# A different static order of the same instructions on the four engines of a 12-block transformer kernel

### What is the reference?

```
for layer in L0, L1, L2, L3:
    h = layernorm(x) * (1 + scale(cond)) + shift(cond)
    x = x + attention(q(h), k(h), v(h))            # L0, L2: head size 64 (L0 with rope); L1, L3: head size 8
    h = layernorm(x) * ... ; x = x + attention(q(h), k(ctx), v(ctx))
    h = layernorm(x) * ... ; x = x + W2 @ act(W1 @ h)
```

### Which lines change?

The scheduler's costs and rules change, and with them the orders. Whether a VectorE step meets GpSimd's step on the port is now judged from the instruction of the step that needs it (`port_from_on`), GpSimd is also made to wait for VectorE, two GpSimd steps give the port back before their end, and the engine that is placed next is chosen by the start of that instruction. `gb` may be placed one block earlier, three costs differ, and the `NUDGE` table is another one with more entries (its first stretch is shown; the other 23 differ likewise). The code that emits the instructions is untouched.

```diff
--- before.py
+++ after.py
@@ -44,8 +44,8 @@
 
 WAIT = {PE: 0.323, DVE: 0.128, ACTE: 0.142, POOL: 0.118}
 SECOND_WAIT = 0.062
-TABLE_LOAD = 1.283
-PORT_SWITCH = 0.04
+TABLE_LOAD = 1.42
+PORT_EARLY = {DVE: 0.17, POOL: 0.09}
 
 
 WINDOW, PHASE, IDLE_BELOW, BUSY_FROM, HALVED = 3.413, 0.9, 0.4, 0.8, 1.95
@@ -129,126 +129,147 @@
 CLASS = {PE: 0, DVE: 1, POOL: 1, ACTE: 2}
 NUDGE = {
     0: {
-      (0, 0): (3, 45, -40), (0, 1): (-95, 61, 0), (0, 2): (92, -164, -28), (0, 3): (-52, 72, -192), (0, 4): (0, 84, 0),
-      (0, 5): (0, -27, 0), (1, 0): (-28, 53, 0), (1, 1): (-33, -23, 124), (1, 3): (66, 29, 0), (4, 0): (-6, -85, 0),
-      (9, 0): (72, 79, 0)},
+      (0, 0): (-26, 200, -8), (0, 1): (-6, -51, 8), (0, 2): (127, 44, 144), (0, 3): (17, 142, -9), (0, 4): (106, -57, 0),
+      (0, 5): (71, -52, 0), (1, 0): (-38, -18, 0), (1, 1): (-33, -23, 124), (1, 2): (-45, -74, 12), (1, 3): (66, 29, 0),
+      (4, 0): (-177, -101, 0), (9, 0): (-8, -73, 0)},
...
@@ -275,7 +296,7 @@
     if b == 0:
         add(POOL, "xb", 0.418, (DVE, "stats"))
     elif b == L3_CROSS:
-        add(POOL, "gb", 0.424, (DVE, "sum", L3_SELF - 1, s), (DVE, "G", L3_SELF, 0))
+        add(POOL, "gb", 0.424, (DVE, "sum", L3_SELF - 2, s), (DVE, "G", L3_SELF, 0))
         add(POOL, "xb", 0.418, (POOL, "gb"), *before)
     elif OUT_ROW[b] is not None:
         add(POOL, "xb", 0.418, *before)
@@ -363,8 +384,8 @@
 
     for g in range(4):
         add(DVE, f"max{g}", 0.597, (PE, "S0" if k != "flat" else f"S{g // 2 * 2}"))
-        add(ACTE, f"exp{g}", 1.26, (DVE, f"max{g}"))
-        add(DVE, f"rcp{g}", 0.084, (ACTE, f"exp{g}"), empties=f"S{g}")
+        add(ACTE, f"exp{g}", 1.278, (DVE, f"max{g}"))
+        add(DVE, f"rcp{g}", 0.09, (ACTE, f"exp{g}"), empties=f"S{g}")
         add(POOL, f"prob{g}", 1.0, (DVE, f"rcp{g}"))
         add(PE, f"PT{g}", 0.437, (POOL, f"prob{g}"), fills=(f"PT{g}",))
         add(DVE, f"PT{g}", 0.6, (PE, f"PT{g}"), empties=f"PT{g}")
@@ -456,10 +477,19 @@
     return 0.0 if old == new else LEAVE[old] + ENTER["turned" if is_transpose(key) else new]
 
 
-def waits_for_port(key):
-
-    return key[0] == DVE and (key[1] in ("norm", "squares", "factors", "heads", "keys")
-                             or key[1] == "sum" and key[2] >= L3_SELF) or key[1][:4] == "prob" or key[1] in (*SUMS, "xb")
+def port_from_on(key):
+
+    _, step, b, _ = key
+    if step == "norm" and b == 0 or step == "sum" and b >= L3_SELF:
+        return 0.21, 0.0
+    if step in ("norm", "heads") or step[:4] == "prob":
+        return 0.0, 0.0
+    return (0.0, 0.13) if step in ("squares", "factors", "keys", "xb", *SUMS) else None
+
+
+def freed_before_end(key):
+
+    return {"power": 0.12, "inverse": 0.6}.get(key[1], 0.0)
 
 
 def kind_of(key):
@@ -529,7 +559,7 @@
     keep = {key: KEEP.get(kind_of(key)[:2], {}).get(key[2], 0) for key in cost}
     tiling = {key: tiling_of(key) for key in cost}
     table_for = {key: table_of(key) for key in cost}
-    port = {key: waits_for_port(key) for key in cost}
+    port = {key: port_from_on(key) for key in cost}
     ahead = {key: AHEAD.get(KIND[key[2]]) if key[0] == PE and key[1][0] == "S" else None for key in cost}
     turning = {key: KIND[key[2]] == "rope" and key[0] == DVE and key[1] in ("Q0", "Q1", "K0", "K1") for key in cost}
 
@@ -539,7 +569,7 @@
     vacant = {i: 0.0 for i in range(BANKS)}
     emptied = {i: None for i in range(BANKS)}
     end, bank_of, table, array = {}, {}, "exp", "whole"
-    pool_from = pool_to = 0.0
+    pool_from = pool_to = port_from = port_to = 0.0
     turned = []
     clock = Clock()
     left = {key: len(after[key]) for key in cost}
@@ -575,8 +605,10 @@
         elif e == ACTE and table_for[key] not in (None, table):
             able += TABLE_LOAD
         start = max(able, t, arrival(key))
-        if port[key] and e == DVE and pool_from <= start - 0.06 < pool_to:
-            start = pool_to + PORT_SWITCH
+        if e == DVE and port[key] and pool_from < start + port[key][0] < pool_to - PORT_EARLY[DVE]:
+            start = pool_to - PORT_EARLY[DVE] - port[key][0] + port[key][1]
+        elif e == POOL and port_from <= start < port_to - PORT_EARLY[POOL]:
+            start = port_to - PORT_EARLY[POOL]
         return start, waits
 
     for key in cost:
@@ -606,9 +638,11 @@
                 score = (start + dislike - LEAN[e] * rank[key], -rank[key], index[key])
                 if best is None or score < best[0]:
                     best = (score, key, start, open_[:n], e, waits)
-            if best is not None and (choice is None or best[2] < choice[2]):
-                choice = best
-        _, key, start, banks, e, waits = choice
+            if best is not None:
+                best += (best[2] + (port[best[1]][0] if e == DVE and port[best[1]] else 0.0),)
+                if choice is None or best[-1] < choice[-1]:
+                    choice = best
+        _, key, start, banks, e, waits, _ = choice
         for taker in cost_on[key]:
             ready[taker].remove(key)
         placed[key] = e
@@ -621,7 +655,9 @@
         array = tiling[key] if e == PE else array
         table = table_for[key] or table
         if e == POOL:
-            pool_from, pool_to = start, free[e]
+            pool_from, pool_to = start, free[e] - freed_before_end(key)
+        elif e == DVE and port[key]:
+            port_from, port_to = start + port[key][0], free[e]
         if turning[key]:
             turned.append((POOL, "R" + key[1], *key[2:]))
         for unit, i in zip(fills[key], banks):
```

### What did one profiled run look like?

The page is one execution under the profiler, slowest core; times in us unless marked ns, Lnnn a source line. Parts: engine busy times, 40 slices in busy tenths (PEclk is TensorE's granted clock), DMA queues, the critical chain, the costliest instruction groups (busy, mean ns, idle before and its releaser), DMA issues.

```text
span 1443.3 us, 40587 instructions
## 1 busy us (share of the span) xinstructions
PE 1382.3 (96%) x15146; PEld 1162.5 (81%) x15146; DVE 1295.3 (90%) x3547; ACT 1093.2 (76%) x4945; POOL 899.8 (62%) x1017
## 2 busy tenths in 40 slices
PE   6999999999989999999999999999999999999987
PEld 5888878888876888888788887778787888878865
DVE  7898999987999998898998999998989998988898
ACT  1668888866877888788885876757888977886766
POOL 4667667644776676556566575785776654665564
PEclk9999999999999999999999999999999999999999
DMA  9400000000000000000000000000000000000000
GB/s 295 134 2 2 2 2 7 2 2 17 9 2 8 14 2 2 2 7 2 7 2 22 9 3 20 6 4 8 2 2 2 2 2 9 11 2 7 13 7 7
DMA packets 17557, 23.81 MB, mean 16 GB/s; under 512 B 4672, under 2 KB 13904, under 8 KB 17360
## 3 DMA queue, kind: packets, MB, share of 16 engines
q1 hardware_dynamic: 15664, 17.49, 4.0%
q10 hardware_dynamic: 1696, 3.72, 0.7%
HBM read 20.13 MB, written 1.07 MB: 15 GB/s over the span
## 4 chain that ended last, share of the span: by engine, by line
PE 59%; DVE 27%; ACT 8%; POOL 4%; issue 1%; ACTq 0%; DMA 0%; SPq 0%; DVEq 0%
PE ps L978 11%; PE ps L1102 10%; DVE negmax L1499 6%; PE ps L1143 6%; PE ps L1129 6%; PE ps L994 5%; ACT E L1192 5%; PE ps L1065 3%; PE ps L1004 3%; PE ps L1092 3%; PE ps L1116 3%; PE ps L1079 3%; PE ps L1154 2%; DVE E L1664 2%; POOL E L1333 2%; DVE E L1567 2%
## 5 line engine op out<-in xcount | busy, mean ns | idle before, releaser
L1192 ACT ACTIVATE E<-ps,negmax 128x128 f32<-128x128 f32 x2048 | 678.4, 494 | 63.7 <-DVE negmax L1499 62.8
L1340 POOL TENSOR_TENSOR E<-E,rinv 128x512 f32<-128x512 f32 x482 | 501.1, 1050 | 280.4 <-DVE rinv L1508 278.9
L1192 ACT ACTIVATION_READ_ACCUMULATOR E<-ps,negmax 128x1 f32 x2048 | 555.5, 304 | 0.0
L1499 DVE TENSOR_REDUCE negmax<-ps 128x4 f32<-128x512 f32 x512 | 326.8, 680 | 29.7 <-PE ps L1065 14.7
L1102 PE MATMUL ps<-consts,E 128*128 128x128 f32 x2048 | 287.0, 277 | 10.7 <-POOL E L1340 7.1
L1102 PEld LDWEIGHTS ps<-consts,E 128*128 128x128 f32 x2048 | 229.9, 142 | 60.4 <-POOL E L1340 30.8
L1230 ACT ACTIVATE E<-ps 128x512 f32<-128x512 f32 x262 | 164.7, 655 | 97.9 <-PE ps L1102 96.9
L1333 POOL TENSOR_TENSOR E<-E,prod 128x512 f32<-128x512 f32 x124 | 160.9, 1308 | 40.3 <-DVE prod L1570 35.1
L1664 DVE COPY E<-ps 128x512 f32<-128x512 f32 x250 | 167.0, 679 | 7.7 <-PE ps L1102 6.6
L1279 POOL TENSOR_TENSOR rstd<-ve,consts 128x1 f32<-128x1 f32 (+1 forms) x192 | 111.8, 584 | 57.6 <-DVE ve L1452 55.9
L1129 PE MATMUL ps<-E,VV 128*64 128x128 f32 x2048 | 130.6, 277 | 1.4 <-ACT E L1230 0.9
(11 more groups left out here) (155 smaller groups left out, 2720.4 us busy)
## 6 DMA issues: line engine op xcount, KB each, us to landing
VV<-all_gates SPq DMA_DIRECT2D x16, 192.0 KB, 3.0
w_f<-res_f SPq DMA_DIRECT2D x6, 256.0 KB, 9.8
w_cq<-res_cq SPq DMA_DIRECT2D x2, 512.0 KB, 9.9
w_co<-res_co SPq DMA_DIRECT2D x2, 512.0 KB, 13.2
w_f<-res_f SPq DMA_DIRECT2D x2, 512.0 KB, 8.4
out_x<-X SPq DMA_DIRECT2D x16, 64.0 KB, 1.5
E<-in_x SPq DMA_DIRECT2D x15, 64.0 KB, 1.9
w_ck<-res_ck SPq DMA_DIRECT2D x2, 384.0 KB, 11.1
```

The lines of the kernel that those rows point to most:

```text
L1192: last = nc.scalar.activation(E[p][:, h, :], bank(u, j * N, (j + 1) * N), ACT.Exp, bias=negmax[p][:, h:h + 1], accum_out=bank(u, j * N, j ...
L1340: tt(e, e, rinv[p][:, T4 * g:T4 * g + T4].unsqueeze(2).broadcast_to([N, T4, N]), ALU.mult).then_inc(done[POOL], 1)
L1499: nc.vector.tensor_reduce(negmax[p][:, T4 * g:T4 * g + T4], bank(u).rearrange("p (h m) -> p h m", h=T4), AX, ALU.max, negate=True).then_in ...
```

### How long did it take before?

| | |
|---|---|
| time, median of 3 runs | 1442.89 us (1442.88 to 1444.26) |
| profiled execution, time | 1445.14 us |
| profiled execution, span in the trace | 1443.3 us |
| TensorE (PE) busy | 1382.3 us |
| ScalarE (ACT) busy | 1093.2 us |
| GpSimd (POOL) busy | 899.8 us |
| TensorE granted clock, mean | 0.994 of full speed |
| longest wait in total: GpSimd's softmax scaling for VectorE's reciprocal | 278.9 us in 194 waits |

### What was predicted before the run?

TensorE (96% busy) and VectorE (90%) were taken to bound the kernel together. Of 34 us of port holding, half, 17 us, goes and 9 us reaches the end: 1442.9 - 9 = 1434 us, 8 chances in 10 between 1419 and 1447.

### Faster or slower?

Change in run time: +2.1%.

The changed kernel is slower: 1473.54 us (median of 4 runs, 1470.23 to 1479.74) against 1443.58 us for the kernel before, a ratio of 1.0207 with a 95% interval from 1.0168 to 1.0246. The profiled execution took 1472.88 us, its span is 1471.1 us.

A forecast was written before the change was run, and what follows sets the result against it.

The forecast's parts named there:

- the strongest way to the other side: New priorities trade port waits for PSUM-bank and operand waits, TensorE gets more gaps; near 1450 us; slower by over 0.2%: 0.19.
- 9 us for the rest of the change: Gain taken at the span's end, between about 5 us (VectorE's 27% chain share) and all 17 us.
- VectorE's holding at the shared port: Long VectorE instructions in norm, gated sum and query scaling rows; together about 34 us of VectorE's time lost.
- half of it: Share of VectorE's port holding that better placement avoids, 17 us; GpSimd, busy 62%, keeps most port steps beside its own.
- the norm: VectorE's norm, 176 instructions, mean 409 ns against a minimum of 317 ns: 16 us of holding.
- the gated sums: VectorE's gated residual sums reading only SBUF, 548 and 623 ns against 281 for the sum reading PSUM: 14 us.
- the query scaling: VectorE's query scaling, 563 ns against the norm's 317 ns, 16 times: 4 us of holding.

### Why was the prediction wrong?

**The main cause of the loss.** The scheduler was allowed to place GpSimd's gate product `gb` right behind the residual sum of layer 2's cross-attention. That sum also sets off the transfer of the gates that `gb` reads, 2.9 to 4.0 us each. GpSimd works through its list in order, so it stood before all 16 of these products, 61.0 us in total and 45.1 us of these behind the issue of the transfer, with a softmax scaling, a residual preparation or a layernorm's power next behind 15 of them. With `gb` alone moved later, 1473.54 us became 1436.3 us; with `gb` left in place and only its wait for the transfer taken away, 1434.32 us. With `gb` alone moved earlier in the kernel before, 1445.45 us became 1507.46 us. (The kernel before took 1443.58 us beside the changed kernel and 1445.45 us beside these three runs.)

**The step that failed.** The prediction named this very thing, the gate product "placed before its gates have landed, holding GpSimd's list", but only as the strongest way to the other side, at a chance of 0.19 and an end near 1450 us, some 7 us of loss. In the sum that gave the forecast it stood at nothing. The runs show 37 to 39 us. The page before had the price, the count and the median time to landing of these transfers:

```profile
VV<-all_gates SPq DMA_DIRECT2D x16, 192.0 KB, 3.0
```

That is 48 us, an estimate for a list that reaches each product as its transfer starts, and 45.1 us were measured. The diff also showed that the simulated dependency ended at the sum, with no time for the transfer. The prediction did not put the two together. GpSimd's low busy share, 62% before, did not soften this hold: the powers and scalings that stood behind `gb` were on the path of TensorE.

**What was right in size.** The prediction took 9 us for the rest of the change. With `gb` moved, the rest is worth 0.57% (0.43 to 0.72%), or 8 us; with the wait taken away 0.71% (0.56 to 0.85%), or 10 us.

**What was wrong in its reasons.** That 9 us came so near was luck. The prediction had 34 us of VectorE's holding at the shared port in three kinds of rows and took half of it away, 17 us. In the changed kernel with `gb` moved, the norm takes 410 ns (409 before), the gated sums 394 and 414 ns (548 and 623 before), the query scaling 602 ns (563 before):

```profile
L1499 DVE TENSOR_SCALAR xn<-X,mv,rstd 128x128 f32<-128x128 f32 x176 | 71.7, 410 | 7.9 <-POOL rstd L1319 7.4
...
L1458 DVE TENSOR_TENSOR X<-xn,X 128x128 f32<-128x128 f32 x32 | 12.6, 394 | 1.1
...
L1524 DVE TENSOR_SCALAR E<-E,qn 128x128 f32<-128x128 f32 x16 | 9.6, 602 | 0.6
...
L1458 DVE TENSOR_TENSOR X<-xn,xb 128x128 f32<-128x128 f32 x16 | 6.6, 414 | 0.6
```

By the same reckoning, 176 x 93, 32 x 115, 16 x 135 and 16 x 285 ns above the durations without holding (the 317 ns of the shortest norm, for the norm and the query scaling; for the gated sums the sum that reads PSUM, 279 ns in this run and 281 before), 27 us remain: 7 us gone, all from the gated sums, and the norm, the largest term, did not move. Against that VectorE took over softmax scalings, 93 instead of 30, and its busy time rose by 8 us (1303.7 against 1295.3). So VectorE's load did not fall; what fell was TensorE's standing still, from 61.0 us to 55.1 us. Which part of the new rules or of the new priorities did that was not parted by a run and stays open.

**Where the lost time stood.** Of the 27.8 us of span, 20.0 are TensorE standing still and 7.8 are the same matmuls taking longer. The first are seen at the transpose behind each layernorm: TensorE's idle time before it was 14.2 us before and 32.0 us in the changed kernel, 21.3 of these for the norm, which waits for the power on GpSimd. The row before, then the row in the changed kernel:

```profile
L942 PE MATMUL ps<-consts,xn 128*128 128x128 f32 x192 | 54.3, 297 | 14.2 <-DVE cn L1461 7.6 <-DVE xn L1459 5.3 <-DVE E L1693 0.5
```

```profile
L978 PE MATMUL ps<-consts,xn 128*128 128x128 f32 x192 | 54.4, 300 | 32.0 <-DVE xn L1495 21.3 <-DVE cn L1497 9.4 <-DVE rinv L1544 0.8
```

### What carries over to other kernels?

A static order (one fixed at build time) needs a time for every hop that a result takes, a transfer between two engines' steps too. Where an engine works through its list in order, one early instruction that waits holds whatever stands behind it, so when a change loosens a dependency in a scheduler, ask first what the instruction really waits for on the chip, multiply that by its count, and compare it with the expected gain. The Trainium skill (page "DMA: Bandwidth & Descriptors", section "Rules for kernel authors") has a rule for transfers in general: issue the DMA early, compute, and wait on its semaphore late. These runs agree, with 37 us between the changed kernel and the one that waits later.

### What did the runs show of the hardware?

The gates' transfers, 192 KB each, landed 2.9 to 4.0 us after their issue (median 3.0), though the DMA engines were busy for 1% to 5% of their time in each of the stretches (28 to 120 us long) into which the trace was cut after 120 us. This is an answer of the trace for that line of the changed kernel:

```profile
L918 SPq DMA_DIRECT2D VV<-all_gates x16: 319/320/332, 267.3 to 1393.0; - x16
...
DMA to landing us min/median/max: 2.9/3.0/4.0
```

One source of the longer matmuls is in the rows: TensorE's granted clock fell where a wait for gates had left TensorE without work. These are three stretches at one such wait, in which GpSimd stood still before `gb` from 308.37 to 312.80 us, and the same stretches with `gb` moved later:

| stretch, us | changed kernel: TensorE busy, clock | `gb` moved later: TensorE busy, clock |
|---|---|---|
| 310 to 314 | 4.00 us, 1.00 | 4.00 us, 1.00 |
| 314 to 318 | 1.92 us, 0.77 | 4.00 us, 1.00 |
| 318 to 322 | 4.00 us, 0.80 | 4.00 us, 1.00 |

With the wait, TensorE was busy for 1.92 of 4 us, and the clock was 0.77 and then 0.80 of full speed, so part of each stretch ran at the lower of its two levels, 1.2 GHz. The transpose that ended the gap took 0.47 us; with `gb` moved the transpose at this place took 0.33 us. Over the whole span the mean clock was 0.987, against 0.994 before and 0.993 with `gb` moved. At this place a stall on GpSimd thus cost TensorE time twice. Not every fall goes with a wait for gates: near the end the clock fell in the kernel before, too (0.83 between 1380 and 1400 us), and with `gb` moved (0.50 between 1400 and 1404 us).

The hold at the shared port is seen in one place of the changed kernel, where a norm of VectorE takes 1.05 us; the shortest norm in a stretch of the kernel before took 0.32 us. A scaling of GpSimd had started 0.07 us earlier (start, duration, in order of time):

```profile
315.14 1.04 POOL L1376 TENSOR_TENSOR E<-E,rinv 128x512 f32<-128x512 f32 x1
315.21 1.05 DVE L1495 TENSOR_SCALAR xn<-X,mv,rstd 128x128 f32<-128x128 f32 x1 [2.09 <-POOL rstd L1315]
```

With `gb` moved later, the norm at this place started 0.10 us before the scaling instead. It took 0.35 us, and the scaling 1.14 us instead of 1.04 us:

```profile
313.30 0.35 DVE L1499 TENSOR_SCALAR xn<-X,mv,rstd 128x128 f32<-128x128 f32 x1
...
313.40 1.14 POOL L1380 TENSOR_TENSOR E<-E,rinv 128x512 f32<-128x512 f32 x1
```

The Trainium skill (page "SBUF — State Buffer", section "Who interferes with whom") states, for VectorE instructions in a mode that uses both of its ports, that the one of the two engines that issues first has the shared pair for its whole instruction. These two places agree that the later one is held. They do not show it held to the recorded end of the other: the first norm ended only 0.08 us behind the scaling, though the shortest norm takes 0.32 us, so it went on some 0.24 us before that end (an estimate from these two figures).
